# Fused adaLN attention and gated-FFN block on 8 cores: last group summed in two banks, late loads split, more warm-up matmuls, steps reordered

**Profiler page.** One profiled execution on the slowest core, in us unless ns is written; L12 is line 12 of the kernel. 1 busy time (PEld: TensorE's weight loads), 2 busy tenths in 40 slices (PEclk: granted clock), 3 DMA queues, 4 the chain that ended last, 5 costly groups with the idle time before them and its releaser, 6 DMA issues.

```text
span 133.6 us, 2730 instructions; the slowest of 8 cores (122.6 to 133.6 us)
## 1 busy us (share of the span) xinstructions
PE 125.5 (94%) x916; PEld 72.4 (54%) x916; DVE 101.6 (76%) x346; ACT 75.6 (57%) x113; POOL 49.3 (37%) x85
## 2 busy tenths in 40 slices
PE   0894999989999999999999999999999999999897
PEld 0663578554875463536363554544455573587585
DVE  5769796979996988989998879798876003755772
ACT  4472336459786684656565543956497798420220
POOL 7050400699765651175890220215152151304000
PEclk9999988888888888888888888888888888888888
DMA  1799746589958680000000000000000000000202
GB/s 39 185 267 311 242 126 189 165 207 281 156 160 191 187 210 7 0 5 5 0 0 0 5 0 0 0 5 2 0 0 5 0 0 0 5 0 0 79 0 79
DMA packets 10806, 10.40 MB, mean 78 GB/s; under 512 B 1450, under 2 KB 9386, under 8 KB 10794
## 3 DMA queue, kind: packets, MB, share of 16 engines
q1 hardware_dynamic: 10794, 10.24, 29.5%
HBM read 4.99 MB, written 0.52 MB: 41 GB/s over the span
## 4 chain that ended last, share of the span: by engine, by line
PE 83%; DVE 5%; DMA 4%; ACT 3%; issue 2%; POOL 1%; SPq 1%
PE ps_o L1121 17%; PE ps_x L1074 15%; PE ps_t L1103 15%; PE ps_t L1042 6%; PE ps_x L1175 5%; PE ps_x L1056 5%; DMA xs<-x 4%; PE ps_t L1183 3%; PE ps_x L1146 2%; PE ps_t L1044 2%; PE ps_t L1175 2%; PE ps_x L1130 2%; PE ps_t L1014 2%; PE ps_t L1056 2%; ACT qs L658 2%
## 5 line engine op out<-in xcount | busy, mean ns | idle before, releaser
L651 ACT ACTIVATE probs<-ps_t 128x1024 f32<-128x1024 f32 (+3 forms) x48 | 37.9, 811 | 19.5 <-PE ps_t L1103 17.7
L794 DVE CUSTOM_DVE_ANT_0 masked_scores<-ps_x,mask_b 128x256 bf16<-128x256 f32 (+1 forms) x58 | 29.6, 549 | 4.3 <-PE ps_x L1074 3.8
L1074 PE MATMUL ps_x<-ks,qs 109*128 109x512 bf16 (+1 forms) x90 | 29.6, 392 | 0.6 <-ACT stage L631 0.4
L558 POOL TENSOR_SCALAR_AFFINE_SELECT probs<-probs 128x256 f32<-128x256 f32 x32 | 13.3, 416 | 39.2 <-ACT probs L651 39.1
L1121 PE MATMUL ps_o<-probs,v 128*17 128x256 f32 (+3 forms) x384 | 27.0, 371 | 0.0
L1103 PE MATMUL ps_t<-qs,ks 109*128 109x256 bf16 (+3 forms) x192 | 26.3, 272 | 0.0
L799 DVE TENSOR_REDUCE mpart<-ps_x 128x1 f32<-128x512 f32 x32 | 21.1, 686 | 3.2 <-PE ps_x L1074 2.7
L1103 PEld LDWEIGHTS ps_t<-qs,ks 109*128 109x128 bf16 x192 | 17.0, 106 | 9.7 <-issue 6.0
L1074 PEld LDWEIGHTS ps_x<-ks,qs 109*128 109x128 bf16 x90 | 8.1, 103 | 13.1 <-issue 4.5
L1121 PEld LDWEIGHTS ps_o<-probs,v 128*17 128x17 f32 x384 | 7.5, 98 | 11.5 <-issue 6.6
L496 POOL TENSOR_SCALAR ln_ve<-ln_mv_ 128x1 f32<-128x1 f32 (+1 forms) x6 | 1.4, 229 | 22.8 <-DVE ln_mv_ L729 22.8
(11 more groups left out here) (160 smaller groups left out, 186.8 us busy)
## 6 DMA issues: line engine op xcount, KB each, us to landing
ks<-parts SPq DMA_DIRECT2D x12, 128.0 KB, 2.4
ks<-parts SPq DMA_DIRECT2D x6, 256.0 KB, 3.5
xs<-x SPq DMA_DIRECT2D x4, 256.0 KB, 6.3
wmt<-wmod_t SPq DMA_DIRECT2D x2, 512.0 KB, 8.0
qs<-parts SPq DMA_DIRECT2D x12, 64.0 KB, 3.9
qs<-parts SPq DMA_DIRECT2D x6, 128.0 KB, 3.2
wm<-wgates SPq DMA_DIRECT2D x1, 512.0 KB, 8.3
wse<-wse_t SPq DMA_DIRECT2D x1, 512.0 KB, 5.9
```

The source lines that it names most:

```text
L558: pool.affine_select(out=pr, in_=pr, compare_op=ALU.is_ge, fill=0.0, base=1, pattern=[[0, HG], [2, OT]], channel_multiplier=-1).then_inc(m ...
L651: act.activation(probs[u % NP_BUF][:, :, 0:width], ps_t[u % 2][:, :, 0:width], ACT.Exp, scale=SCORE_SCALE).then_inc(exp_done, 1)
L794: ins = dve.tensor_tensor_reduce(out=masked_scores[:, n % NMASKED, h * keys:(h + 1) * keys], in0=bank[:, h * keys:(h + 1) * keys], in1=mas ...
L1074: mm = pe.matmul(bank[:, h * keys:(h + 1) * keys], qs[:, c, hs.start + h, mt, q0:q0 + P], ks[:, key0 // CK, hs.start + h, mt, key0 % CK:ke ...
```

**Timings so far.**

- median of 3 runs: 135.95 us (135.71 to 136.17)
- the profiled execution: its own time: 135.3 us
- its span, core 5, the slowest: 133.6 us, mean granted TensorE clock 0.836
- core 4: 133.4 us, clock 0.837
- cores 0 to 3, 6, 7: 122.6 to 125.7 us, clock 0.973 to 1.000
- core 5, busy: PE 94%, DVE 76%, ACT 57%, POOL 37%
- core 5, chain that ended last: PE 83%, DVE 5%, DMA 4%, ACT 3%, issue 2%, POOL 1%

**Computes.**

```python
# x: (4, 1024, 256); 16 heads of 16; causal attention; 8 experts, top 2 of 7 gate scores; all float32
mod = (silu(c) @ wmod).reshape(4, 6, 1, 256)            # sa, ca, ga, sb, cb, gb
ga, gb = sign(g) * maximum(abs(g), 0.25)                 # for both gates
h = layernorm(x) * (1 + ca) + sa
q, k, v = h @ Wq.T + bq, h @ Wk.T + bk, h @ Wv.T + bv    # split into 16 heads
attn = softmax(where(causal, q @ k.T, -inf) / sqrt(256))
x = x + ga * ((attn @ v) @ Wo.T + bo)
h = layernorm(x) * (1 + cb) + sb
w = top_k(softmax(h @ W_gate), 2); w = w / w.sum()
x = x + gb * (h @ W_shared.T + w.sum() * (h @ W_expert.T) + bias)
```

**Patch.** Four things. The last group (c=1, t=3) is no longer summed in one bank: its units 46 and 47, which touch only the second half of its queries, go to a bank of their own in one step, and VectorE adds that bank to the copied one (`sum`), after which the first half of the queries (block 2) and the second (block 3) are turned separately. The expert weights, the gate weights and the residual rows are loaded in a step `last`, behind all copies of ORDER, with a semaphore of their own; output weights and biases stay in `late`. FILL[1] goes from 5 to 9 and FILL[2] from 1 to 8. ORDER is a new list; in `gate_top` seven operations for one or two blocks become five for one block, two of them reductions with a second output.

```diff
+LAST_G = GROUPS - 1
+ENDED = max(u for u in range(NU) if UNITS[u][3] < P)
-FILL = (17, 5, 1, 3, 8, 1, 1, 12)
+FILL = (17, 9, 8, 3, 8, 1, 1, 12)
 ORDER = """
-    silu, srow, spread, copy 0 1 3, tails, krow 0, qrow 0, stats 0, norm 0 0, fill 0, fill 1, modc 0, bvb,
-    h 0 1, h 0 0, copy 0 1 2, qk 0 1, qk 0 0, stats 1, part 0 1 1, part 0 1 2, rstd 0 0, part 0 0 1, norm 0 1,
+    tails, silu, krow 0, spread, krow 1, rstd 0 0, stats 0, qrow 0, krow 2, srow, fill 0, qrow 1, norm 0 0,
+    fill 1, copy 0 1 2, modc 0, rstd 0 1, h 0 0, h 0 1, fill 2, copy 0 1 3, stats 1, part 0 1 1, part 0 1 2,
...
-attend 45, weigh 42, gate 1, gtop 0, turn 1 1, copy 1 1 1, gtop 1,
-attend 46, weigh 43,
-attend 47, out 0, weigh 44, base 0, weigh 45, out 1, base 1, weigh 46, weigh 47, fill 3, on 3 0, turn 1 2,
-    on 2 0, turn 1 3, rows 2, on 2 1, on 3 1, out 2, stats2 2, rows 3, wo 2 1, aggr2 2, stats2 3, aggr2 3,
-    finish 0, wo 3 1, norm 1 2, ffn 0 1, finish 1, ffn 1 1, norm 1 3, h2 2 0, h2 2 1, bias 2, h2 3 0, h2 3 1,
-    ffn 2 0, ffn 3 0, rstd 1 2, gsoft 2, bias 3, gate 2, gate 3, out 3, base 2, ffn 2 1, gtop 2 3, finish 2,
-    fill 4, ffn 3 1, base 3, finish 3, fill 5, gsoft 3, fill 6, fill 7, rstd 1 3
+attend 45, weigh 42, turn 1 2, gsoft 1,
+attend 46, copy 1 1 1, weigh 43,
+attend 47, rstd 1 2, on 2 0, weigh 44, copy 1 1 3, last, sum, weigh 45, out 0, weigh 47, turn 1 3 0, gtop 0,
+    rows 2, out 1, on 2 1, turn 1 3 1, fill 3, out 2, on 3 0, wo 2 1, stats2 2, on 3 1, aggr2 2, gtop 1,
+    stats2 3, aggr2 3, rows 3, norm 1 2, finish 0, norm 1 3, wo 3 1, ffn 0 1, out 3, h2 2 0, h2 2 1,
+    finish 1, ffn 1 1, h2 3 0, h2 3 1, ffn 2 0, rstd 1 3, gate 2, gsoft 2, bias 2, bias 3, ffn 3 0, base 2,
+    gate 3, ffn 2 1, fill 4, gtop 2, ffn 3 1, gsoft 3, fill 5, fill 6, gtop 3, finish 2, base 3, finish 3,
+    fill 7
 """
+            def last_loads():
                 sp.dma_start(wse[:, :, :, :], wse_t.rearrange("(k p) (e n) -> p k e n", p=P, e=2)
-                               ).then_inc(late_loaded, 16)
-                sp.dma_start(wse_g[:, :, 0, D:D + E_GATE], ...).then_inc(late_loaded, 16)
-                sp.dma_start(x1[:, :, :], xo.rearrange("(i p) d -> p i d", p=P)).then_inc(late_loaded, 16)
+                               ).then_inc(last_loaded, 16)
+                sp.dma_start(wse_g[:, :, 0, D:D + E_GATE], ...).then_inc(last_loaded, 16)
+                sp.dma_start(x1[:, :, :], xo.rearrange("(i p) d -> p i d", p=P)).then_inc(last_loaded, 16)
...
             def group_out(g):
-                act.wait_ge(pv_done, LAST_UNIT[g] + 1)
+                act.wait_ge(pv_done, (ENDED if g == LAST_G else LAST_UNIT[g]) + 1)
...
+            def add_ends():
+                tile_wait(dve, ("weigh", NU - 1))
+                dve.wait_ge(po_evac, GROUPS)
+                both = ot[:, LAST_G % 2, P:CQ]
+                dve.tensor_tensor(both, bank_of(("weigh", NU - 1))[:, P:CQ], both, ALU.add).then_inc(tile_dve, 1)
...
-            def gate_top(*blocks):
-                # for each block: reciprocal, tensor_scalar, max, tensor_tensor, reciprocal, tensor_scalar, tensor_tensor
+            def gate_top(i):
+                top, scores = top8[:, i, 0:2], score[:, i, 0:2]
+                dve.wait_ge(g_step[i], 2)
+                dve.max(top8[:, i, :], lexp[:, i, :]).then_inc(g_step[i], 1)
+                dve.reciprocal(lrec[:, i:i + 1], lsum[:, i:i + 1]).then_inc(g_step[i], 1)
+                dve.wait_ge(g_step[i], 4)
+                dve.tensor_tensor_reduce(out=scores, in0=top, in1=lrec..., accum_out=tsum[:, i:i + 1])
+                dve.wait_ge(g_step[i], 5)
+                dve.reciprocal(trec[:, i:i + 1], tsum[:, i:i + 1]).then_inc(g_step[i], 1)
+                dve.wait_ge(g_step[i], 6)
+                dve.tensor_tensor_reduce(out=wtop[:, i, :], in0=scores, in1=trec..., accum_out=wsum[:, i:i + 1])
...
+            def weigh_ends():
+                bank = claim(("weigh", NU - 1))
+                pe.wait_ge(exp_done, NU)
+                pe.wait_ge(mask_done, masked_before(NU - 1))
+                for u in range(ENDED + 1, NU):
+                    c, t, j, first, width, masked = UNITS[u]
+                    for h in range(HG):
+                        mm = pe.matmul(bank[32 * h:32 * h + DH + 1, first:CQ], v[:, j, HG * t + h, :],
+                                       probs[u % NP_BUF][:, h, 0:width], start=(u == ENDED + 1), stop=(u == NU - 1))
+                mm.then_inc(tile_mm, 1)
+            def turn(c, t, *half):
+                first, n = (half[0], 1) if half else (0, CI)
                 pe.wait_ge(po_evac, g + 1)
+                if first:
+                    taken(pe, ("weigh", NU - 1))
```

More of the change, by code:

```diff
@@ L121 @@
 ORDER = """
-    silu, srow, spread, copy 0 1 3, tails, krow 0, qrow 0, stats 0, norm 0 0, fill 0, fill 1, modc 0, bvb,
-    h 0 1, h 0 0, copy 0 1 2, qk 0 1, qk 0 0, stats 1, part 0 1 1, part 0 1 2, rstd 0 0, part 0 0 1, norm 0 1,
-    qk 0 2, copy 0 1 4, v 0 0, h 1 0, rstd 0 1, qk 0 3, h 1 1, gbc, part 0 0 2, part 0 2 1, qk 1 0, part 0 3 1,
-    krow 1, fill 2, krow 2, krow 3, part 0 3 2, qk 1 3, copy 0 1 5, copy 0 1 0, drop, score 0 1 0, score 0 0 0,
-    copy 0 0 1, score 0 1 1, qk 1 1, score 0 1 2, score 0 1 3, score 0 0 1, qrow 1, score 0 1 4, qk 1 2,
@@ L127 @@
[L127 to L176, removed]
-attend 39,
[L178 to L181, removed]
@@ new lines @@
+    fill 1, copy 0 1 2, modc 0, rstd 0 1, h 0 0, h 0 1, fill 2, copy 0 1 3, stats 1, part 0 1 1, part 0 1 2,
+    part 0 0 1, qk 0 1, qk 0 0, part 0 0 2, copy 0 1 4, norm 0 1, qk 0 2, copy 0 1 5, qk 0 3, copy 0 0 1,
+    gbc, h 1 1, part 0 2 1, modc 1, krow 3, h 1 0, part 0 2 2, drop, v 0 0, qk 1 0, part 0 3 1, score 0 1 0,
+    score 0 1 1, copy 0 1 0, score 0 1 2, qk 1 1, score 0 0 0, score 0 0 1, score 0 1 3, score 0 0 2,
+    part 1 0 1, part 1 1 1, score 0 0 3, qk 1 2, score 0 1 4, score 0 0 4, part 0 3 2, v 0 1, copy 0 0 2,
@@ new lines @@
+    part 1 2 1, score 0 1 5, score 0 0 5, split 0 1 0, split 0 1 1, v 1 0, qk 1 3, split 0 0 0, split 0 0 1,
+    m 0 0, bvb, m 0 1, split 0 1 2, split 0 0 2, v 1 1, split 0 0 3, part 1 0 2, split 0 1 3, split 0 1 4,
+    split 0 0 4, score 0 2 0, part 1 3 1, copy 0 2 2,
+attend 0, score 0 2 1,
+attend 1, score 0 2 2, score 0 3 0, part 1 2 2,
+attend 2, score 0 3 1, copy 0 1 1, score 0 2 3, part 1 3 2, weigh 0,
+attend 3,
+attend 4, part 1 1 2, score 0 2 4,
+attend 5, score 0 2 5, weigh 1, split 0 2 0, score 0 3 2, split 0 2 1, weigh 2, weigh 3, split 0 2 2,
+    score 0 3 3, score 0 3 4,
@@ new lines @@
+attend 6, score 0 3 5, split 0 2 3, split 0 3 0, copy 0 0 4, bvo, weigh 4, split 0 3 1, weigh 5, split 0 2 4,
+    scale 0, copy 0 0 5, turn 0 0, split 0 3 2, m 0 2,
+attend 7, split 0 3 3, split 0 3 4, weigh 6, score 1 0 0, score 1 0 1,
+attend 8, score 1 0 2, score 1 0 3, m 0 3, weigh 7, score 1 0 4,
+attend 9, copy 0 0 0, score 1 0 5,
+attend 10, score 1 0 6, score 1 0 7, weigh 8,
+attend 11, score 1 0 8,
+attend 12, score 1 0 9, score 1 0 10, weigh 9, scale 1, score 1 0 11, weigh 10, score 1 0 12,
@@ new lines @@
+attend 13, copy 0 0 3, score 1 0 13, turn 0 1, split 1 0 0, weigh 11,
+attend 14,
+attend 15, split 1 0 1, score 1 1 0, split 1 0 2, weigh 12, split 1 0 3, on 0 0, score 1 1 1, weigh 13,
+    split 1 0 4, late, on 1 0, copy 0 3 5, score 1 2 0, score 1 1 2, copy 0 2 3, m 1 0, weigh 14,
+    score 1 1 3, weigh 15, score 1 1 4, scale 2,
+attend 16, score 1 1 5, wo 0 0,
+attend 17, copy 0 2 0, score 1 1 6, score 1 1 7,
+attend 18, score 1 1 8, weigh 16, copy 0 3 0, turn 0 2, turn 0 3, weigh 17, score 1 1 9,
@@ new lines @@
+attend 19, score 1 1 10, score 1 2 1, weigh 18, copy 0 2 5, score 1 1 11, wo 1 0,
+attend 20, score 1 1 12, on 0 1, copy 0 3 2,
+attend 21, score 1 1 13, split 1 1 0, split 1 1 1, split 1 1 2, split 1 1 3, weigh 19,
+attend 22, wo 0 1, score 1 2 2, split 1 1 4, score 1 2 3,
+attend 23, weigh 20, copy 0 3 4, copy 0 3 1, copy 0 2 4, score 1 2 4, stats2 0, m 1 1, rstd 1 0, aggr2 0,
+    weigh 21, norm 1 0, weigh 22, copy 0 2 1, score 1 2 5, weigh 23,
+attend 24, score 1 2 6, copy 0 3 3, score 1 2 7, copy 1 0 0,
@@ new lines @@
+attend 25, score 1 2 8, score 1 2 9, weigh 24,
+attend 26, score 1 2 10, score 1 3 0,
+attend 27, weigh 25, copy 1 1 2, score 1 2 11, copy 1 0 1,
+attend 28, score 1 2 12, score 1 2 13, split 1 2 0,
+attend 29, weigh 26, copy 1 0 3, bias 0, score 1 3 1, split 1 2 1, split 1 2 2, h2 0 0,
+attend 30, split 1 2 3, split 1 2 4, weigh 27, copy 1 1 5, score 1 3 2, score 1 3 3, score 1 3 4,
+attend 31, weigh 28, rstd 1 1, m 1 2, weigh 29, score 1 3 5, weigh 30, score 1 3 6, on 1 1,
+attend 32, score 1 3 7, weigh 31, score 1 3 8, wo 1 1,
@@ new lines @@
+attend 33, score 1 3 9, weigh 32, stats2 1, score 1 3 10, copy 1 1 4, norm 1 1, copy 1 0 5, score 1 3 11,
+attend 34, score 1 3 12,
+attend 35, aggr2 1, score 1 3 13, weigh 33, split 1 3 0, turn 1 0, h2 0 1,
+attend 36, split 1 3 1,
+attend 37, split 1 3 2, split 1 3 3, ffn 0 0, split 1 3 4, weigh 34, m 1 3,
```

(103 more changed lines are left out.)

4 lines of the change are left out of this document (1 added, 3 removed).

**Estimate beforehand.** It took TensorE's work and gaps on core 5, at clock 0.81, as the bound. The sum was 135.95 + 0.1 (start) - 0.4 (middle) - 0.9 (end) = 134.75, say 134.7 us, range 132.9 to 136.6.

**After the run.** Change in run time: -7.3%.

| | kernel before | changed kernel |
|---|---|---|
| first measurement, median of 4 | 136.06 us (135.71 to 137.08) | 131.49 us: 126.67, 136.33, 136.30, 125.61 |
| beside each other on one chip, lowest and median | 125.71 and 127.06 us (16 times, highest 137.11) | 124.83 and 125.59 us (12 times, highest 126.72) |

The ratio of the first measurement is 0.927 (0.910 to 0.944), that of the second 0.994 (0.990 to 0.998). The times of both kernels fall in two groups, 125 to 129 us and 135 to 137 us, and wherever the clocks of the cores are on record, a time lies in the upper group exactly when two or four cores were granted 0.81 of TensorE's clock.

A forecast was written before the change was run, and what follows sets the result against it.

The forecast's parts named there:

- the time is set by core 5: Whole kernel: core 5, granted clock 0.81 by 20 us, TensorE 94% busy; only shortening TensorE's work or gaps counts.
- The added fills: Start: 11 more filling matmuls, at most 1.4 us, fall almost wholly into TensorE's idle 10 to 15 us; 0.1 us lost.
- The end: After the middle: block 2 no longer waits behind block 3; 0.9 us gained, despite an addition and second turn on VectorE.
- the rows of block 3: End: gathered rows, 0.53 + 0.53 us, and one expert product cover the 3.1 us to the normalisation at 124.20.
- The copy of the last bank: End: it hides behind the 16 matmuls of units 46 and 47; no separate size given.
- The shorter top-two step: End: the shorter top-two chain is no gain, since two blocks were interleaved and now follow one another.
- The middle: Between start and end: the new order may close some waits where the chain leaves TensorE and open others; 0.4 us gained.
- the later load of the expert weights: Middle: it frees the copies, which core 5's chain nowhere waits for, so nothing is gained.

**Why the prediction was wrong.**

The main cause of the measured difference, 136.06 to 131.49 us, is the clock that TensorE was granted. In the first measurement the kernel before ran near 136 us all four times, the level at which two or four cores are granted 0.81, and the changed kernel only two times of four, otherwise 125.6 and 126.7. With both beside each other on one chip, and only executions without such cores, the change is worth 0.6% (0.994, 0.990 to 0.998): medians of 125.6 and 126.4 us.

- **The clock was taken as given.** This is the step that failed. The prediction said that the time is set by core 5, whose clock falls to 0.81 by 20 us, and that only what shortens TensorE's work or its gaps can count. It priced every term at that clock and put the low end of the range at 132.9 us. But the fall isn't a fixed part of the kernel: the kernel before had it in 17 of 39 later executions, the changed kernel in none of 12 and, counting the first four, 2 of 16. So four of four in the first measurement was also the luck of the draw. The row that should have opened the range was in sight: in the profile of the kernel before five of the eight cores had lost clock for a moment (0.973 to 0.986) and core 7 none.
- **The added fills were priced as cost only.** The prediction let the 11 added matmuls fall into the gap from 10 to 15 us for 0.1 us lost. They do fit there and cost 0.3 us on cores at full clock, but what they do is to shorten a stand of TensorE ahead of the first projection from 1.5 to 0.65 us. With the longer stand the clock halved on five of the eight cores of the profile, and the product behind it took up to 2.05 us instead of 1.14. With the old numbers of fills in the new order the half clock was back on 34 of 104 cores against 1 of 96; with the new fills alone in the old kernel it was on 3 of 56 against 158 of 312. This is all that the change brings where no core is at 0.81, and more: the fills alone have a ratio of 0.988, the whole change 0.994, and the lowest times are 124.4, 124.8 and, for the kernel before, 125.7 us.
- **The start got slower, which the prediction missed.** The first tile of the normalised input is modulated at 13.34 us, not at 11.80 to 12.68, so 0.7 to 1.5 us later. By the traces of core 5 GpSimd's power for the first normalisation begins 0.54 later, with one more row of the keys written ahead of the statistics, and takes 0.85 longer beside another such row on VectorE (2.38 us instead of 1.53). With that second row moved back the power took 1.53 us again and the tile came 0.85 us earlier, but VectorE then made TensorE stand for 3.77 us instead of 1.72 at 25 to 29 us, the clock halved there, and all ten executions took over 137 us. The first row wasn't tried alone.
- **The end was right in direction and too large.** Of 0.9 us predicted, 0.3 to 0.6 came. The prediction expected the rows of block 3 to cover the wait for the normalisation of block 2, where it counted 0.85 us of dry TensorE from the chain. The chain leaves TensorE there, but TensorE worked in between: it stood for 0.65 us on that core and for 0.75 on core 7, and the change leaves 0.40. The copy of the last bank does hide behind the matmuls of the second bank, as predicted: with one bank again TensorE stood 0.58 us for it and the kernel was 0.4 us longer. It is no gain over the kernel before, though, whose TensorE stood for only 0.10 us at the copy. The shorter top-two step wasn't tried alone.
- **The middle gave nothing.** The 0.4 us predicted for the new order isn't there: between first modulated tile and last fills the new order needs 106.66 us at the least and the old one with the same end 106.57. That the later load of the expert weights is worth nothing was right as far as the sum shows; it wasn't tried alone.

That the kernel became faster, as forecast, is luck where no core is at 0.81: the gains were expected from the middle and the end, and they came from the fills, which stood in the sum as a loss.

At equal clock the balance is this. A core that keeps the full clock throughout is 0.8 us slower after the change (123.0 against 122.2 us), a core at 0.81 about 1 us slower (134.45 against 133.5). The slowest core of an execution is 0.8 us faster all the same (125.6 against 126.4), since in the kernel before half of all cores have a half-clock stretch (158 of 312), and in each of the 16 executions beside the change at least one of the eight had.

What stays open is what leads to 0.81, and so how much of the difference between the first medians the change brought about. Kernels with few half-clock stretches had cores at 0.81 in 3 of 41 executions: the change, the new fills alone, the change with one bank for the last group, and the new end on the old order. The others had them in 35 of 66: the kernel before, with its first four at 136 us, the change with the old numbers of fills, and the change with the row of the keys moved back, which had them in ten of ten. That is a strong association, and the runs of a kernel lay close together in time, so part of it can be drift. A half-clock stretch isn't a needed step on the way: the two cores of the first profile that fell to 0.81 had none, and had stood for 1.52 us like the others.

**What to carry to other kernels.**

Look at the granted clock of every core before pricing a change: where the cores differ, the clock is a term of the sum that the change can move, and the forecast has two levels, not one. A stand of TensorE in the start is worth filling with matmuls that nobody reads, even where they shorten nothing by themselves, since what the stand can cost comes afterwards. A step of another engine that is moved to close one gap must be watched for the stand that it opens elsewhere. The size of a gap is read from TensorE's own timeline, not from the time that the chain spends on other engines. Compare kernels by the cores and executions of equal clock; here the raw medians said 3.4%, and like with like 0.6%.

**What the runs showed of the hardware.**

- **The 0.81 comes to pairs of cores and lasts.** Core 5 of the kernel before held 0.81 from about 17 us to its end. In single executions of the two kernels it was cores 4 and 5, 2 and 3, 0 and 1, or 0 to 3, often while other cores of the same die kept 1.00; with the row of the keys moved back it was two, four or six cores. The Trainium skill, "TensorE: Matmul & The Clock Gate", section "Seeing it yourself", tells of a limiter at 13/16 that takes a whole die once three of its cores run dense matmuls, and holds while the load lasts. The traces agree on the value (13/16 is 0.8125, and they show 0.81) and on its lasting. They don't agree on the whole die, nor on its being the rule: all eight cores ran the same dense matmuls, and none was at 0.81, in all 12 executions of the change when run again.
- **Half clock follows a stand of TensorE on some cores and not on others.** In the kernel before all eight cores stood for 1.51 or 1.52 us ahead of the same product at full clock. On core 0 the next 3 us had 0.51, and on cores 4, 5 and 7 the clock stayed 1.00. With the old fills in the new order it was 1.40 us and four of eight. A stand of 1.72 us at 26 us in the changed kernel cost no core its clock, and one of 3.77 us at the same place, with the row of the keys moved back, halved it on all eight. So the length of the stand alone doesn't decide; what does stays open.
- **VectorE slows GpSimd.** The power of four numbers per partition took 2.38 us instead of 1.53 while VectorE multiplied bf16 rows for 1.36 us. The Trainium skill, "GPSIMD Engine Reference", section "1. Specifications", says that GpSimd's interfaces to SBUF are shared with VectorE and names the forms of instruction that contend. These rows agree that the two engines hinder each other; which of those forms this instruction has, no row shows.
